# An adaptive-norm block with a routed feed-forward: second product moved behind the next tile's first

### What is the reference?

```python
# x: 4 batches x 1024 tokens x 128; 8 experts, hidden 512, state 64
h = layernorm(x) * (1 + ca) + sa
x = x + ga * attn(h)     # diagonal complex state-space scan over the tokens, skip, layer norm
h = layernorm(x) * (1 + cb) + sb
gate = softmax(h @ Wg + bg); e = argmax(gate)          # top-1 routing
y = gate[e] * (silu(h @ W1[e] + b1[e]) @ W2[e] + b2[e])
out = x + gb * y
```

### Which lines change?

The second product of a tile is issued after the first product of the next tile. For batches 1 and 3 the projection of a batch's second half is issued between the two halves of the gate of the batch before. The eight placings of the last batch stand together, ahead of scatters 9 and later. The ring of row buffers grows from 8 to 14 and that of output buffers from 6 to 12. The shift of a batch's rows is split into halves around ranks and weights, and the activation table for SiLU is loaded earlier.

```diff
--- before.py
+++ after.py
@@ -60,7 +60,7 @@
     ALONE = 11
     WGT, TOK, GB = DM, DM + 1, DM + 2
     ROW = GB + DM
-    GROW, AHEAD, NW1, NOUT = 8, 5, 4, 6
+    GROW, AHEAD, NW1, NOUT = 14, 5, 4, 12
     WB = DH + HC
     PAD = -NA % 4
     GW = DM + NE
@@ -481,8 +481,10 @@
                 if t == 0:
                     pool.wait_ge(dest_ready, g + 1)
                     pool.wait_ge(weight_ready, g + 1)
+                    pool.wait_ge(h2_ready, 2 * g + 1)
+                    pool.wait_ge(gb_out, 16 * NG)
+                if t == TPH:
                     pool.wait_ge(h2_ready, 2 * g + 2)
-                    pool.wait_ge(gb_out, 16 * NG)
                 q = g * TPG + t
                 nc.gpsimd.indirect_dma_start(rows, bass.IndirectOffsetOnAxis(ap=dest[:, q:q + 1], axis=0),
                                              pay[:, q, :], None).then_inc(placed[g], 16)
@@ -509,9 +511,7 @@
                 scatter(j)
             for t in range(TPG):
                 place(LAST, t)
-                if t % 2 == 1:
-                    scatter(9 + t // 2)
-            for j in range(9 + TPG // 2, NT):
+            for j in range(9, NT):
                 scatter(j)
             for q in range(NOUT):
                 pool.wait_ge(stored[q], 16 * len(range(q, NT, NOUT)))
@@ -680,6 +680,8 @@
                     norm1(2)
                 turn3(r)
                 rstd_3(r)
+                if r == LAST - 1:
+                    nc.scalar.preload_act_table_set(SILU_TANH)
                 scale3(r)
                 if r == 1:
                     rstd_1(3)
@@ -687,7 +689,6 @@
                     norm1(3)
 
 
-            nc.scalar.preload_act_table_set(SILU_TANH)
             turn_tile(0)
             silu_tile(0)
             turn_tile(1)
@@ -857,10 +858,14 @@
                 turn1(r + 1)
                 project(r + 1, 0)
                 turn2(r)
-                gate(r)
                 if r == 1:
-                    count(1)
-                project(r + 1, 1)
+                    gate(r)
+                    count(r)
+                    project(r + 1, 1)
+                else:
+                    gate(r, (0, 1))
+                    project(r + 1, 1)
+                    gate(r, (2, 3))
 
 
             tile_expert = {}
@@ -919,8 +924,7 @@
             up(1)
             mix(LAST, 1)
             count(LAST - 1)
-            down(1)
-            for j in range(2, NT):
+            for j in range(2, NT + 1):
                 if j + 1 < NT:
                     turn_tile(j + 1)
                 if j == 6:
@@ -933,8 +937,9 @@
                     gate(LAST, (2, 3))
                 if j == 12:
                     count(LAST)
-                up(j)
-                down(j)
+                if j < NT:
+                    up(j)
+                down(j - 1)
 
         @block.vector
         def _(dve):
@@ -1202,9 +1207,9 @@
                     dve.wait_ge(hg_ready, TPG * (g - 1))
                 stats(g, lambda t: x[:, g * TPG + t, :], st3, sm3, stats3)
 
-            def shift(g):
+            def shift(g, hs=range(2)):
                 dve.wait_ge(hg_ready, TPG * (g + 1))
-                for h in range(2):
+                for h in hs:
                     t0 = g * TPG + h * TPH
                     V.tensor_tensor(pay[:, t0:t0 + TPH, 0:DM], hg[:, h * TPH:(h + 1) * TPH, 0:DM],
                                     modb[:, g, 0, :].unsqueeze(1).broadcast_to([P, TPH, DM]),
@@ -1356,9 +1361,10 @@
             residual(2)
             choose(1)
             ln1_end(3)
-            shift(1)
+            shift(1, (0,))
             ranks(1)
             weight(1)
+            shift(1, (1,))
 
             scan_block(2)
             tile_list(1, 0, NA)
@@ -1367,10 +1373,11 @@
 
             scan_block(LAST)
             choose(2)
-            shift(2)
+            shift(2, (0,))
             finish(0)
             ranks(2)
             weight(2)
+            shift(2, (1,))
             finish(1)
             tile_list(2, NA, NB)
             finish(2)
@@ -1388,10 +1395,11 @@
             finish(8)
             choose(LAST)
             finish(9)
-            shift(LAST)
+            shift(LAST, (0,))
+            finish(10)
             ranks(LAST)
-            finish(10)
             weight(LAST)
+            shift(LAST, (1,))
             tile_list(LAST, NB, NT)
             for j in range(11, NT):
                 finish(j)
```

### What did one profiled run look like?

How to read it: one execution, slowest core, us unless ns; L and a number is a source line. 1 busy time by engine, 2 the same in 40 slices (tenths; PEclk the granted TensorE clock), 3 DMA queues, 4 the chain that set the end, 5 groups by cost and what they waited for, 6 DMA issues and landing times. The chain is left out here.

```text
span 259.1 us, 4185 instructions
## 1 busy us (share of the span) xinstructions
PE 165.0 (64%) x1033; PEld 136.4 (53%) x1033; DVE 112.5 (43%) x417; ACT 110.3 (43%) x379; POOL 108.0 (42%) x114
## 2 busy tenths in 40 slices
PE   0837996765376799666767650486776666677620
PEld 0433854544265679555656640375666555566610
DVE  4867929899897956867033610001111001111100
ACT  2287377544526466434463330224334444433310
POOL 6820010017567000788820587723444444434440
PEclk9999787996559579999999995558999999999995
DMA  3799509305214524565967572864555556653000
GB/s 108 186 293 313 164 28 283 96 0 164 82 45 163 164 63 126 128 219 104 237 142 205 163 165 71 188 148 118 118 133 113 129 133 146 143 137 61 0 2 0
DMA packets 39823, 34.19 MB, mean 132 GB/s; under 512 B 5956, under 2 KB 32632, under 8 KB 39800
## 3 DMA queue, kind: packets, MB, share of 16 engines
q1 hardware_dynamic: 32416, 27.19, 37.8%
q0 software_dynamic: 7152, 6.34, 12.9%
q10 hardware_dynamic: 232, 0.40, 0.6%
HBM read 22.31 MB, written 12.05 MB: 133 GB/s over the span
## 5 line engine op out<-in xcount | busy, mean ns | idle before, releaser
L500 POOL DMA_INDIRECT out_x<-outb,grow x39 | 61.4, 1574 | 53.7 <-DVE outb L1324 44.1
L907 PE MATMUL bank<-W2s,hid 128*128 x312 | 46.9, 295 | 40.1 <-ACT hid L643 40.1
L907 PEld LDWEIGHTS bank<-W2s,hid 128*128 128x128 f32 x312 | 39.4, 198 | 45.1 <-issue 45.0
L487 POOL DMA_INDIRECT rows<-pay,dest x32 | 34.6, 1081 | 63.6 <-DVE pay L1271 55.0
L1324 DVE SCALAR_TENSOR_TENSOR outb<-bank,grow 128x128 f32<-128x128 f32 x39 | 13.6, 349 | 102.7 <-PE bank L907 102.4
L643 ACT ACTIVATE hid<-bank,w1t 128x128 f32<-128x128 f32 x156 | 44.5, 368 | 30.3 <-PE bank L884 30.1
L884 PE MATMUL bank<-hTt,w1t 128*128 128x128 f32 x312 | 43.9, 286 | 0.2 <-ACT hTt L635 0.2
L884 PEld LDWEIGHTS bank<-hTt,w1t 128*128 128x128 f32 x312 | 40.5, 203 | 0.2 <-ACT hTt L635 0.2
L635 ACT COPY hTt<-bank 128x128 f32<-128x128 f32 x39 | 10.3, 265 | 57.8 <-PE bank L874 57.8
L874 PE MATMUL bank<-ident,grow 128*128 128x128 f32 x39 | 11.3, 291 | 9.8 <-DMA grow<-rows 9.8
L752 PE MATMUL bank<-hT,BT 128*128 128x512 f32 x16 | 12.2, 857 | 5.9 <-DVE drive L1130 3.1
(11 more groups left out here) (220 smaller groups left out, 210.9 us busy)
## 6 DMA issues: line engine op xcount, KB each, us to landing
w1t<-w1b SPq DMA_DIRECT2D x39, 258.0 KB, 3.0
grow<-rows SPq DMA_DIRECT2D x39, 129.0 KB, 2.9
x<-in_L_attn_u SPq DMA_DIRECT2D x4, 512.0 KB, 5.6
W2s<-in_L_ffn_W SPq DMA_DIRECT2D x8, 256.0 KB, 5.4
w1b<-in_L_ffn_W SPq DMA_DIRECT2D x1, 2048.0 KB, 10.2
pay<-modb SPq DMA_DIRECT2D x4, 512.0 KB, 5.3
out_x<-x SPq DMA_DIRECT2D x4, 512.0 KB, 4.8
rows<-blank SPq DMA_DIRECT2D x8, 129.0 KB, 3.1
```

The source lines that it names most:

```text
L487: nc.gpsimd.indirect_dma_start(rows, bass.IndirectOffsetOnAxis(ap=dest[:, q:q + 1], axis=0), pay[:, q, :], None).then_inc(placed[g], 16)
L500: nc.gpsimd.indirect_dma_start(out_rows, bass.IndirectOffsetOnAxis(ap=grow[j % GROW][:, TOK:TOK + 1].bitcast(I32), axis=0), outb[j % NOUT] ...
L907: i = nc.tensor.matmul(y_bank(j)[:, 0:DM], hid[j % 2][:, k, :], W2s[:, bass.ds(e, 1), k, :].rearrange("p o d -> p (o d)"), start=False, st ...
```

### What were the times without the change?

| what | before |
|---|---|
| median of 3 runs (lowest, highest) | 261.2 us (259.81, 261.57) |
| profiled execution: time, span | 260.81 us, 259.1 us |
| TensorE products busy | 165.0 us (64%) |
| VectorE busy | 112.5 us (43%) |
| ScalarE busy | 110.3 us (43%) |
| GpSimd busy | 108.0 us (42%) |
| TensorE clock granted, 150 to 176 us | 0.61 |
| TensorE clock granted, 176 to 250 us | 1.00 |
| last scaling, last scatter, end of the span | 248.74, 249.93, 259.1 us |

### What happened to the run time?

The kernel now needs 17.3% less time.

The changed kernel takes 215.76 us (median of 4 runs, 215.45 to 219.58). Against the kernel before, timed beside it, the ratio is 0.8267, with a 95% interval of 0.8215 to 0.8319. The profiled execution has a span of 213.7 us, 45.4 us less than before.

The account below looks back on a forecast made before the run. The prediction took one tile's own chain as the bound, with the last batch second. Earlier resumption 18 us, 23 tiles 24 us, less some 2 us for register loads, and about 1 us at the front gave 220 us (210 to 231).

Parts of the forecast that it names:

- The tile's own chain: From tile 2 on, first product, SiLU and second product in sequence bind the kernel: 3.47 us a tile, 2.4 us after.
- the term of 1.05 us a tile: Late tiles: each saves about 1.05 us as the next first product fills TensorE's idle time; 23 tiles, 24 us.
- Register loads of 2 us: TensorE's tiles: some 2 us taken off the gain for register loads that the idle time used to hide.
- The last batch arrives earlier: Last batch's placing runs from 132 to 142 us, so tiles resume at about 146.5 us, not 164.4 us: 18 us.
- The wait for it: TensorE's stall before the last batch's tiles stays near 8 us, since the tiles before it also end earlier.
- the slow clock: Behind the stall, the first product still takes 1.91 us: about 5 us over two or three tiles, kept unchanged.
- the front: At the kernel's start, the projection and the table load are worth about 1 us.
- The way to a slower kernel: Late tiles: W1 ring, four deep, starves if landings stretch; 3.6 us a tile, about 265 us; chance of slower 0.02.

### Why was the prediction right, and where its sizes were off?

The forecast was 220 us (210 to 231 us) against 261.2 us before; the kernel takes 215.76 us. The main cause is the move of the second product behind the next tile's first. With that move alone the kernel before takes 230.22 us (ratio 0.8863, interval 0.8821 to 0.8906), and with that move alone undone the changed kernel takes 249.95 us, 34.2 us more. TensorE used to stand 1.16 us a tile while ScalarE did SiLU; now it does the second product of the tile before in that time, and a late tile takes 2.25 us, not 3.47 us.

**The tile's own chain was the limit: right, but the gain was put too low.** The prediction took 2.4 us a tile, on the ground that the first product to SiLU's end is 2.37 us. That bound holds only where one PSUM bank is filled by the first product and emptied by SiLU. The late tiles alternate between two banks of PSUM, the memory that takes TensorE's products, so only TensorE's own 2.25 us is left. Held to one bank in all tiles, the kernel took 222.83 us, with 2.45 us a tile. So the term of 1.05 us a tile measured 1.22 us; over the 22 intervals of the late tiles that is 26.9 us, where the prediction counted 24 us.

**Register loads of 2 us: not there.** The prediction took off 2 us for loads of the experts' numbers into TensorE's registers. In the changed kernel no gap ahead of a second product shows from 155 us on. Held to one bank it has six, 3.1 us together, one in four tiles, which is how often the program loads those numbers. So a cost of about that size appeared where one bank left no slack, and the second bank hid it, though not in every run: with the move alone, and with the row ring at 8, one gap of between 0.5 and 0.6 us stayed among the late tiles.

**The last batch arrives earlier: right.** Forecast 146.5 us, measured 147.30 us (164.37 us before), 17.1 us of the 18 us counted. The placing was forecast from 132 to 142 us and ran from 132.83 to 142.69 us. With the three scatters put back among the placings the kernel took 221.81 us, 6.0 us more, close to three scatters at 1.9 us each.

**The wait for it: right; the slow clock: put too high.** The wait was forecast near 8 us and is 7.72 us. The slow clock behind it was kept at 5 us over two or three tiles. Before the change it reached into three tiles, 14.57 us (164.63 to 179.20), 4.2 us more than three at the full clock; now the first two tiles take 4.14 and 2.61 us, 6.75 us in all, which is 2.25 us more than two at the full clock. The 1.9 us between these are a gain that the sum did not have.

**Closing the sum.** From the first late transpose to the last scaling it was 84.4 us before (164.37 to 248.74) and is 55.4 us now (147.30 to 202.75): 28.9 us, of which 26.9 us are the shorter tiles and 1.9 us the shorter slow phase. With the 17.1 us in front that is 46 us, against 45.4 us in the spans; from the last scaling to the end of the span it takes 0.6 us longer than before. The prediction's sum was 41 us: it had the tiles 2.9 us too low, took off 2 us of register loads that do not show, lacked the 1.9 us of the clock, and counted 18 and 1 us for the earlier arrival and the front, which are 17.1 us together. The errors cancel in part.

**What the prediction left out: the row ring.** It gave the deeper rings no term, and assumed that faster tiles alone would bring the last batch's gate and count some 11 us earlier. With the move alone the last batch's placing began at 140.10 us, 4.1 us earlier than before; with the whole change it began 11.4 us earlier. With the ring of row buffers alone back at 8 the changed kernel took 223.73 us, 8.0 us more. At that depth tile 8's rows wait for tile 0's scatter, which GpSimd issues behind batch 2's placings; TensorE stood 5.48 us there, and the last batch's placing began at 138.02 us and not at 132.83 us, 5.2 us later, and the late tiles at 153.73 us and not at 147.30 us. The first late row load, too, waits there for a scatter behind the placings: it was issued 3.8 us after the last placing, against 2.4 us with 14 buffers. With both rings short the time was 223.89 us, so the output ring adds nothing measurable to that loss; a short output ring beside 14 row buffers was not run. Before the change the same wait at tile 8 was 0.47 us, since the tiles came too slowly to meet it. The forecast of 146.5 us was thus met by luck: a part of the change that it had not priced cleared the way. The range would have held without it.

**Why the parts don't add up.** The move alone leaves 0.8863 of the time and everything but the move 0.9633; their product is 0.854, and the measured ratio is 0.8267. The difference, some 7 us, fits the row ring's 8 us, which count once the tiles are fast; how much the ring is worth with slow tiles was not run by itself. What the projection, the table load and the split shift give was not run alone either. Batch 2's placing starts 1.8 us earlier (102.36 us against 104.20 us), but with the move alone it already starts at 102.95 us, so what is theirs stays open.

**The way to a slower kernel did not happen.** The W1 ring of four was to starve if transfers landed late. The transfer engines' share rose from 0.49 to 0.84 in the late tiles, near the forecast 0.8, but the median landing of their W1 loads only from 2.8 to 3.2 us, and TensorE had no idle time in 46 us. The 265 us of that rival leave out the earlier arrival: with it, 23 tiles at 3.6 us instead of 2.4 us add 28 us to the forecast, some 248 us.

### What carries over to other kernels?

When an engine waits once a loop for another engine's answer, issue the next turn's independent work in that place, and then recompute the limit with the buffers that the loop has: with one bank the bound is the chain from write to release (2.45 us here), with two the engine's own work (2.25 us). Next ask which waits the slower loop had kept short: a ring slot that is released by a queue busy with something else cost 0.47 us before and 5.48 us at the new speed, so a ring that was deep enough for the old loop has to be priced again.

### What did the runs show of the hardware that was not expected?

- A short wait was enough for the low clock. With the move undone, TensorE ran at a granted clock of 1.00 from 149 to 152.9 us, although it stood 1.16 us in each tile; then it stood 2.88 us, and from 156.04 to 161.35 us the granted clock was 0.50, the 1.2 GHz level. The first product there took 1.92 us, against 1.06 us at the full clock. That is much like the changed kernel behind its wait of 7.72 us: 1.91 us, with a granted clock of 0.61 from 147.2 to 154 us and 1.00 afterwards. In the kernel before it was 0.50 from 164.3 to 176 us. The Trainium skill, TensorE: Matmul & The Clock Gate, section "What's actually happening", says that "the default state is throttled, and activity releases the throttle"; these traces agree, in that the low clock stands behind waits and is gone after some tiles of work.
- Transfers stretched moderately under load. In the late tiles, with the transfer engines' share up from 0.49 to 0.84, the median landing of a W1 load went from 2.8 to 3.2 us, that of a row load from 3.1 to 3.8 us and that of a scatter from 4.1 to 5.2 us. The Trainium skill, DMA: Bandwidth & Descriptors, section "Latency and other measured facts", gives an access latency of HBM, the chip's large memory, of 0.2 us on average and 2 us at high load; the rise in these traces has that sign, but no run here measures the access by itself.
